# Two VectorE operands of a graph kernel moved from SBUF to PSUM: the number row of a comparison and the unused input of a running sum

## The edit

A copy of `iota` is put into PSUM bank 4 ahead of the last two passes, and the one-hots of four tiles read it there instead of in SBUF. In the first pass the scan's second operand, which its second operation (bypass) does not use, is one column of bank 7, cleared once and broadcast, instead of the mask in SBUF. To keep bank 7 free for that, the degree products of the first pass take banks 4 to 6 instead of 4 to 7.

```diff
+        iota_banked = bank[4][:, 0:P]
...
-                    mm = pe.matmul(bank[4 + v % 4][:, r * 4:r * 4 + 3], row_oh[:, ROW_BUF[v], r * P:(r + 1) * P],
+                    mm = pe.matmul(bank[4 + v % 3][:, r * 4:r * 4 + 3], row_oh[:, ROW_BUF[v], r * P:(r + 1) * P],
...
-            def place_of_block(b, kb, base):
+            def place_of_block(b, kb, base, beside=mask):
 
                 link(dve.tensor_scalar(mask, kb, iota[:, ds(b, 1)], None, ALU.is_equal))
-                link(dve.tensor_tensor_scan(scan_out, mask, mask, base[:, ds(b, 1)], ALU.add, ALU.bypass))
+                link(dve.tensor_tensor_scan(scan_out, mask, beside, base[:, ds(b, 1)], ALU.add, ALU.bypass))
...
-                    dve.tensor_tensor(oh[:, GROUP * q:GROUP * (q + 1), :], iota[:, :].unsqueeze(1).to_broadcast([P, GROUP, P]),
+                    dve.tensor_tensor(oh[:, GROUP * q:GROUP * (q + 1), :], iota_banked.unsqueeze(1).to_broadcast([P, GROUP, P]),
                                       loc[:, ds(o * RING + GROUP * q, GROUP)].unsqueeze(2).to_broadcast([P, GROUP, P]), ALU.is_equal).then_inc(S["one_hot"], GROUP)
...
-                sums = bank[4 + v % 4][:, 0:4 * RING].rearrange("p (r w) -> p r w", w=4)[:, :, 0:3]
+                sums = bank[4 + v % 3][:, 0:4 * RING].rearrange("p (r w) -> p r w", w=4)[:, :, 0:3]
...
             def first_pass():
 
+                link(dve.memset(bank[7][:, D:D + 1], 0.0))
+                unused = bank[7][:, D:D + 1].to_broadcast([P, J])
...
-                        place_of_block(i * 3 + u // 16, src_kb, sm["base_s"])
+                        place_of_block(i * 3 + u // 16, src_kb, sm["base_s"], unused)
...
+            link(dve.tensor_copy(iota_banked, iota[:, :]))
             octet_pass(2, s_loc, firsts_of_s, 0, own_rows)
             octet_pass(3, d_loc, firsts_of_d, P, forward_rows)
```

## What the kernel has to compute

```python
# layer 0 (first pass: the sum over edges of x[src] * norm)
deg_out = segment_sum(edge_weight, src); deg_in = segment_sum(edge_weight, dst)
norm = edge_weight * rsqrt(deg_out[src] * deg_in[dst] + EPS)
agg = segment_sum((x @ W6)[src] * norm[:, None], dst)
...
# layer 3 (last two passes: one per direction, 128 features each)
y_forward  = segment_sum((x @ W_f.T)[row] * ew[:, None], col)
y_backward = segment_sum((x @ W_b.T)[col] * ew[:, None], row)
x = layernorm(x + concat(y_forward, y_backward) + bias)
```

## The kernel as it stood

| | |
|---|---|
| median of three runs | 8507.46 us |
| the profiled execution: its time, and its span in the trace | 8508.66 us, 8506.6 us |
| PE busy, share of the span | 5557.7 us, 65% |
| DVE (VectorE) busy | 4132.9 us, 49% |
| ACT (ScalarE) busy | 2201.5 us, 26% |
| POOL (GpSimd) busy | 4446.9 us, 52% |
| L636, gathers from three tables, 880 each | 879.0, 865.4 and 867.5 us |
| L666, gathers of the first pass (536 of them in this group) | 552.5 us, mean 1031 ns |
| L1933, one-hots of four tiles, 220 in each of the two last passes | 151.9 and 151.7 us, mean 692 ns |

### Its profile

One profiled execution on the slowest core, in us unless ns is written; L12 is line 12 of the kernel. 1 busy time (PEld: TensorE's weight loads), 2 busy tenths in 40 slices (PEclk: granted clock), 3 DMA queues, 4 the chain that ended last, 5 costly groups with the idle time before them and its releaser, 6 DMA issues. The chain is left out here.

```text
span 8506.6 us, 118151 instructions
## 1 busy us (share of the span) xinstructions
PE 5557.7 (65%) x23180; PEld 3827.5 (45%) x23181; DVE 4132.9 (49%) x9489; ACT 2201.5 (26%) x3649; POOL 4446.9 (52%) x4461
## 2 busy tenths in 40 slices
PE   5456666577888887986666666797555554555553
PEld 4334344355556555764444444454333333333332
DVE  8766666445555555974555555464222222222224
ACT  4112112136666662032222222243000100010101
POOL 0266666626666664015555555203666666666664
PEclk7566666699999998577888878897555555555555
DMA  2144344332222221332222222311221113111112
GB/s 81 41 107 107 107 107 108 106 101 81 81 80 80 83 81 31 112 127 72 73 72 72 73 71 73 79 32 42 56 56 49 45 45 44 45 45 45 45 45 63
DMA packets 309257, 608.59 MB, mean 72 GB/s; under 512 B 89531, under 2 KB 163591, under 8 KB 309065
## 3 DMA queue, kind: packets, MB, share of 16 engines
q0 software_dynamic: 184128, 466.71, 20.8%
q1 hardware_dynamic: 125064, 141.13, 5.5%
HBM read 563.79 MB, written 50.13 MB: 72 GB/s over the span
## 5 line engine op out<-in xcount | busy, mean ns | idle before, releaser
L892 PE MATMUL banks<-ring,oh 128*128 128x128 f32 x3520 | 1337.2, 492 | 1245.2 <-DMA ring<-bwd_table,stage_i 374.5
L892 PEld LDWEIGHTS banks<-ring,oh 128*128 128x128 f32 x3520 | 871.9, 312 | 1710.5 <-issue 1709.5
L1285 ACT ACTIVATE banks<-iota 128x1024 f32<-128x1024 f32 x442 | 454.0, 1027 | 3002.1 <-DVE acc L1952 1451.6
L636 POOL DMA_INDIRECT ring<-h_table,stage_i x880 | 879.0, 999 | 665.9 <-issue 338.5
L636 POOL DMA_INDIRECT ring<-fwd_table,stage_i x880 | 865.4, 983 | 484.3 <-issue 272.5
L636 POOL DMA_INDIRECT ring<-bwd_table,stage_i x880 | 867.5, 986 | 416.4 <-issue 205.3
L1326 ACT ACTIVATE ring<-big 128x889 f16<-128x889 f16 x840 | 830.1, 1032 | 545.3 <-PE banks L981 339.6
L981 PE MATMUL banks<-ring,big 128*128 128x445 f16 (+1 forms) x3360 | 826.0, 370 | 153.7 <-ACT ring L1326 134.9
L1106 PE MATMUL banks<-big,oht 128*128 x2640 | 456.8, 339 | 478.3 <-ACT oht L1441 458.6
L666 POOL DMA_INDIRECT big<-x_and_degree,stage_i x536 | 552.5, 1031 | 361.0 <-PE banks L929 147.7
L929 PE MATMUL banks<-big,oh 128*128 128x256 f32 x1072 | 461.7, 592 | 342.3 <-DVE oh L1924 268.3
(11 more groups left out here) (447 smaller groups left out, 8797.6 us busy)
## 6 DMA issues: line engine op xcount, KB each, us to landing
big<-places_in_block SPq DMA_DIRECT2D x111, 256.0 KB
acc<-places_in_block SPq DMA_DIRECT2D x74, 384.0 KB
ring<-h_table,stage_i POOLq DMA_INDIRECT x880
ring<-fwd_table,stage_i POOLq DMA_INDIRECT x880
ring<-bwd_table,stage_i POOLq DMA_INDIRECT x880
big<-x_and_degree,stage_i POOLq DMA_INDIRECT x536
h_table<-hq SPq DMA_DIRECT2D x50, 128.0 KB, 1.7
x_table<-ring SPq DMA_DIRECT2D x25, 256.0 KB, 2.1
```

The costliest lines, as they stand in the source:

```text
L636: pool.indirect_dma_start(out=gbuf[:, u % RING, 0:width], out_offset=None, in_=table, in_offset=bass.IndirectOffsetOnAxis(ap=stage_i[:, v, ...
L892: pe.matmul(sums_by(h, P)[:, ds(slot, 1), :].rearrange("p a f -> p (a f)"), oh[:, u, :], gbuf[:, u, 0:P], start=False, stop=False, skip_gr ...
L1285: act.activation(sums_by(h, P), iota[:, :].unsqueeze(1).to_broadcast([P, 1024 // P, P]), ACT.Copy, scale=0.0).then_inc(S["sums_cleared"], 1)
```

## Timing with the edit

Run time stayed within half a per cent, up by 0.18%.

The changed kernel took 8516.85 us (median), the kernel before 8498.56 us (8481.61 to 8520.43), in 41 executions of each. The ratio is 1.0018, with a 95% interval of 1.0011 to 1.0024. One slow execution of the changed kernel, of 9275.93 us, is left out of the ratio. The 100 us that were forecast are not there. The profiled execution of the changed kernel took 8503.37 us, its span was 8501.4 us.

The account below looks back on a forecast made before the run. The prediction took GpSimd's issuing of gathers to largely set the pace where the change acts. It summed 8507 - 50 (last two passes) - 50 (first pass) = 8407 us, 8 times in 10 between 8340 and 8465.

Parts of the forecast that it names:

- The 100 us that were forecast: Whole kernel: 50 us saved in the last two passes and 50 us in the first, from 8507 to 8407 us.
- The mechanism on GpSimd: Gathers beside VectorE: a second SBUF stream holds GpSimd up, 2.03 instead of 0.95 us inside the scan; PSUM frees it.
- 63 us of busy time in both passes: Last two passes: gathers average 986 ns, 0.036 us over the undisturbed one, times 1760.
- the way to a slower kernel that was named: Broadcast PSUM operand slows one-hots by 0.35 us on each of 440, adding 150 us; slower by over 0.3%: 0.04.
- GpSimd's issuing of gathers largely sets the pace: Where the change acts: TensorE idles mostly on gathered rows; 880 gathers at 0.95 plus 0.30 us take 1100 us a pass.
- 50 of the 63 us: Last two passes: 50 us counted as saved, since the ring of eight buffers and waits on products and one-hots stay.
- 50 of the 79 us in the first pass: First pass: 59 us from shorter gathers, some 20 us from delayed starts; 50 us counted because GpSimd also waits on products.

Follow-up runs that it names:

- light products: Products of first and last two passes read operands' upper halves as bf16: 8537.58 us (1.0017) on the kernel before, 8523.23 us (1.0007) on the changed one.
- run 690: Not a run number: 690 counts GpSimd's small instructions of 0.60 to 0.80 us in the run with light products on the changed kernel, 8523.23 us (1.0007).

## Afterwards

### Why the prediction was wrong

The forecast was 8407 us, 100 us less than before; the kernel took 8516.85 us beside 8498.56 us for the kernel before, a ratio of 1.0018 (1.0011 to 1.0024). The main cause: in the last two passes the time of GpSimd's instructions does not set the length of the pass. A gather occupies GpSimd for 0.95 to 0.99 us plus 0.30 us before the next, and most gathers do start at that pace, but long pauses bring the average to 1.46 us, in all kernels that kept the 880 gathers a pass and their products. What GpSimd saves goes into the pauses: in one pass its busy time fell from 867.5 to 833.1 us and its idle time rose from 416.4 to 450.8 us; distances of more than 2 us between two starts were 73 before and 88 after, and took 34 us more. Across kernels whose mean gather took anything from 0.900 to 1.015 us, the pass took 1282 to 1291 us.

**The mechanism on GpSimd was right.** The prediction said that VectorE instructions with two SBUF operands hold GpSimd up and that one operand in PSUM frees it. Gathers that start inside the running sum fell from 2.04 to 0.95 us on average, the mean gather of the last passes from 983 and 986 to 945 and 947 ns. Predicted were 63 us of busy time in both passes; 68 us went. In the first pass 42.1 us of GpSimd's busy time went (911.5 to 869.4 us for all its 888 gathers).

**VectorE was right too.** The comparison of four tiles stayed at 692 and 691 ns and the running sum at 1.97 us (median 1968 and 1964 ns), so the way to a slower kernel that was named did not occur.

**The step that failed: "GpSimd's issuing of gathers largely sets the pace", and so 50 of the 63 us, and 50 of the 79 us in the first pass, count.** The evidence for it was that TensorE's idle time ended mostly on gathered rows, 374.5 and 332.9 us. But a wait for rows says that the rows were late, not that GpSimd had been busy. The prediction even had the floor in hand, 1100 us for 880 undisturbed gathers, and never set it beside the pass's length. With the disturbance in, the floor is 880 × (0.986 + 0.30) = 1132 us; the pass was 1282.5 us long. These 151 us in which GpSimd was held up by something else are over four times what the change could free in a pass. The idle time that the profile gave for GpSimd said the same: 416.4 us before the 880 gathers of that pass, where 880 × 0.30 us makes 264 us. That alone did not make the forecast wrong: had the pauses been independent of GpSimd, a saving between them would still have shortened the pass. They were not. The step took it that GpSimd's saving leaves the other waits as they are, and gave 13 us of 63 away for them; the runs show that the waits took all of it. In the first pass the same sum is 911.5 + 888 × 0.30 = 1178 us, and the pass took 1433.1.

**What does set 1.46 us.** Runs took candidates away one at a time.

- Not GpSimd's time: with a second comparison from SBUF behind each of the first, the mean gather rose to 1.006 and 1.015 us and the kernel took 1.0007 times the time before (0.9994 to 1.002). With 64 instead of 128 rows in each gather it fell to 0.900 and 0.904 us, and the ratio was 1.0012 (1.0003 to 1.0022).
- Not TensorE's products alone: with products of 286 ns a tile instead of two of 423 ns, and the change on top, the ratio was 1.0007 (0.9994 to 1.002). With no products at all in the last passes it was 0.9941 (0.9926 to 0.9957) with the change and 0.9944 (0.9919 to 0.9969) without it; passes of 1241 to 1247 us were still 138 to 150 us over GpSimd's own time. Leaving out the products was worth 23 us a pass on that chip, where the kernel before took 8416.75 us; the rest of the difference to 1286 us goes with the chip (an earlier pass of 880 gathers that no run changed took 1391 us there and 1417 us in the kernel before on the first chip).
- Not bytes and not packets: rows of half and of twice the size gave 1.0003 (0.9994 to 1.0013) and 1.001 (0.9999 to 1.002), the latter with 9% more packets in the whole kernel.
- The number of gathers: with half of them, and all the products and comparisons kept, the passes took 669.7 and 667.0 us instead of 1288.1 and 1281.7, and the kernel 7230.48 us (0.8587, 0.8559 to 0.8615 of the kernel before on the same chip).

So the time goes with the number of indirect gathers and what belongs to each, at 1.46 us in the kernel (1.41 us with no products, on the faster chip), whatever each moves and however long it occupies GpSimd between 0.90 and 1.02 us. Part of it shows in the trace. With dense gathers there are stretches in which small register and wait instructions of TensorE's sequencer take 0.70 us each, against about 0.05 otherwise; at the product's line the longest is 1387 ns in the kernel before, 737 ns in the changed one, 1425 ns with the light products on top, and only 66 ns with half of the gathers. In such a stretch light products of 0.27 us came 2.2 to 2.9 us apart, the buffers came free late, and GpSimd waited on them. In the kernel itself pauses with such instructions make up about half of the time in pauses of more than 2 us (79 of 142 and 52 of 130 us before the change).

**What stays open.** What in a gather costs the 1.46 us, and why the pauses grow when GpSimd gets faster, was not found. Issuing, bytes, rows and packets are excluded. Its completion signals were not varied, and halving the gathers also halved GpSimd's instructions around them and TensorE's waits for landings, so those remain possible too. The ring of eight buffers was not made larger; against it speaks that with half of the gathers four buffers came round in 6.1 us each, while eight take 11.7 us each in the kernel; and in the first pass, where a buffer is reused only after 40 tiles, gathers start no closer together (1433.1 us for 888), though that pass has other work too. With half of the gathers GpSimd waited mostly on products (337.7 us of its idle time in both passes), so 0.76 us a tile is what the other engines can do and not a measure of the gathers. In the first pass only the two facts are measured that 42 us of GpSimd's time went and the pass did not become shorter (1433.1 and 1438.3 us), and that light products did not shorten it (1452.9 and 1451.6 us, with the granted clock at 0.50 instead of 0.63); that the same limit holds there is an inference. The 0.18% by which the kernel became slower is also unexplained: the profiled execution of the changed kernel was 5 us shorter than the one before (8503.37 against 8508.66 us), so no stage of the trace shows it.

### What to carry to other kernels

Before time saved on an engine is counted, set count × (duration + smallest gap) for that engine beside the length of the stage; here that is 1.29 us a gather against 1282.5 / 880 = 1.46. If the stage is much longer, something else holds the engine up, even when the waits name that engine's results as what others wait for: a wait names who came last, not why it was late. Such a gap is a warning and not a proof. A stage can alternate between the engine's own pace and pauses of another origin, and then a saving still counts, if the pauses stay as they are. Here they grew by what was saved. What tells the two apart is a run that changes the engine's time in another way: with a second disturbing comparison, or with 64 rows a gather, the passes did not follow either. And a contention that is real, and removed as expected, may be worth nothing: 110 us of GpSimd's busy time went here and no microsecond of the kernel's.

### What the runs showed of the hardware that was not expected

- Indirect gathers started 1.46 us apart on average over a pass of 880 (1.41 us, 1241 to 1247 us a pass, with no products and on a chip that is 1% faster), though most follow each other 1.25 us apart. At 1.46 us, sizes of 256, 512 and 1024 bytes a row and 64 or 128 rows made no difference.
- Halving the rows of a gather took only 0.045 us off its 0.946 us on GpSimd; between these two nearly all of its cost is fixed.
- Under dense gathers the register and wait instructions of TensorE's sequencer have stretches of 0.70 us each, up to 1425 ns for one at the product's line, with median 51 ns (light products on the changed kernel); with half of the gathers the longest is 66 ns. GpSimd's small instructions slow down in the same stretches: in the last two passes of that light run 690 of them took 0.60 to 0.80 us, and 219 of these began within 20 ns of a slow one of TensorE's, as if both waited for the same thing.
- A second operand in SBUF disturbs GpSimd even when the operation does not use it: the running sum ignores it, and the gathers that started inside it took 2.04 us on average until the operand was moved to PSUM, then 0.95 us. A broadcast PSUM operand did not lengthen the VectorE instruction (692 and 691 ns).
- What waits for a product can start long after the product's recorded end. Timeline of the kernel before:

```profile
6800.51 0.69 DVE L1933 TENSOR_TENSOR oh<-iota,s_loc 128x512 f32<-128x512 f32 x1 [4.65 <-PE banks L892]
...
6805.03 0.79 PE L892 MATMUL banks<-ring,oh 128*128 128x128 f32 x2 [0.48 <-DMA ring<-fwd_table,stage_i]
...
6809.94 0.79 PE L892 MATMUL banks<-ring,oh 128*128 128x128 f32 x2 [0.41 <-DMA ring<-fwd_table,stage_i]
...
6812.88 0.69 DVE L1933 TENSOR_TENSOR oh<-iota,s_loc 128x512 f32<-128x512 f32 x1 [10.55 <-remote]
6813.55 0.95 POOL L636 DMA_INDIRECT ring<-fwd_table,stage_i  x1 [1.53 <-remote]
```

Each comparison waits for four more tiles' products than the one before it. The trace records the products of eight tiles between these two comparisons, the fourth at 6805.03 us, and the second comparison starts only at 6812.88 us. GpSimd's next gather, which needs a buffer back, starts after it, and TensorE's next product at 6813.81 us: one of the kernel's pauses, and one with no slow stretch like that of the light products in it. The Trainium skill says in "Perfetto Trace Analysis", section "Tensor Engine Instruction (MATMUL, LD_WEIGHTS)", that TensorE's end time in a profile is estimated from the instruction's size and a delay for SBUF, and not observed. These rows are in keeping with that, but they do not prove it: a late signal would look the same.
